# A two-layer relational graph network with residual and layer norm: the order of five small steps of VectorE in the second stage

**Profile.** One profiled execution on the slowest core, in us unless ns is written; L12 is line 12 of the kernel. 1 busy time (PEld: TensorE's weight loads), 2 busy tenths in 40 slices (PEclk: granted clock), 3 DMA queues, 4 the chain that ended last, 5 costly groups with the idle time before them and its releaser, 6 DMA issues.

```text
span 2688.5 us, 54276 instructions
## 1 busy us (share of the span) xinstructions
PE 2433.9 (91%) x14252; PEld 2012.4 (75%) x14252; DVE 2367.3 (88%) x5422; ACT 1785.8 (66%) x3948; POOL 1814.1 (67%) x1630
## 2 busy tenths in 40 slices
PE   0239999999999999999999999889999999999997
PEld 0028888888887878888888888677777777777775
DVE  4939999999998889999999999879999999999998
ACT  0029989989898889899998998634444444444443
POOL 2757777777776667777777777666666666666664
PEclk9969999999999999999999999999999999999999
DMA  5335666666666766666666566454444444444442
GB/s 86 92 103 181 186 185 186 188 181 184 188 185 174 169 172 186 183 183 191 181 185 185 184 189 183 145 143 139 136 138 135 137 136 134 133 131 130 122 116 58
DMA packets 231419, 419.78 MB, mean 156 GB/s; under 512 B 48884, under 2 KB 153460, under 8 KB 231004
## 3 DMA queue, kind: packets, MB, share of 16 engines
q1 hardware_dynamic: 176588, 315.35, 34.5%
q0 software_dynamic: 51200, 94.10, 18.5%
q10 hardware_dynamic: 3584, 9.83, 1.3%
HBM read 248.41 MB, written 181.85 MB: 160 GB/s over the span
## 4 chain that ended last, share of the span: by engine, by line
PE 32%; issue 28%; DVE 20%; ACT 10%; DMA 4%; POOL 3%; DVEq 2%; SPq 0%; ACTq 0%; POOLq 0%
PE psum L1035 10%; PE psum L1051 10%; DVE st_d L868 5%; ACT work L591 4%; PE psum L1019 3%; DVE st_e L985 3%; ACT xt_hi L575 3%; POOL onehot L459 3%; DVE work L908 2%; PE psum L1062 2%; DMA trow<-typ_slots 2%; PE psum L1045 2%; DVE work L895 2%; ACT work L574 2%; PE psum L1073 2%
## 5 line engine op out<-in xcount | busy, mean ns | idle before, releaser
L487 POOL TENSOR_TENSOR xt_lo<-work,xt_hi 128x512 fp32r<-128x512 f32 x392 | 502.0, 1300 | 303.2 <-ACT xt_hi L575 303.2
L908 DVE SCALAR_TENSOR_TENSOR work<-work,psum 128x1024 f32<-128x1024 f32 x400 | 486.3, 1216 | 10.9 <-issue 10.8
L914 DVE TENSOR_REDUCE work<-work 128x256 f32<-128x1024 f32 x400 | 486.3, 1216 | 7.0
L1051 PE MATMUL psum<-root_lo,ht_hi 128*128 128x256 f32 x1568 | 436.0, 278 | 0.0
L1051 PE MATMUL psum<-root_hi,ht_hi 128*128 128x256 f32 x1568 | 436.0, 278 | 0.0
L1051 PE MATMUL psum<-root_hi,ht_lo 128*128 128x256 f32 x1568 | 435.9, 278 | 0.0
L591 ACT ACTIVATE work<-work,nb_d,rs_d 128x256 f32<-128x256 f32 (+1 forms) x784 | 410.2, 614 | 1.3 <-DVE nb_d L887 1.3
L1155 PE MATMUL psum<-root_sb,work 128*128 128x256 f32 x1600 | 380.3, 381 | 0.8 <-ACT work L666 0.8
L474 POOL DMA_INDIRECT work<-agg,slot_ix x200 | 204.3, 1021 | 195.3 <-DVE work L959 186.0
L857 DVE TENSOR_TENSOR work<-psum,work 128x512 f32<-128x512 f32 x392 | 270.0, 689 | 67.0 <-PE psum L1051 41.3
L847 DVE SCALAR_TENSOR_TENSOR ht_lo<-psum,ht_hi 128x512 fp32r<-128x512 f32 x392 | 267.8, 683 | 56.5 <-ACT ht_hi L563 47.0
(11 more groups left out here) (124 smaller groups left out, 5339.0 us busy)
## 6 DMA issues: line engine op xcount, KB each, us to landing
work<-in_x SPq DMA_DIRECT2D x195, 512.0 KB, 5.8
out_y<-work SPq DMA_DIRECT2D x195, 512.0 KB
src_rows<-work SPq DMA_DIRECT2D x200, 128.0 KB, 4.0
agg<-work SPq DMA_DIRECT2D x200, 128.0 KB
work<-src_rows SPq DMA_DIRECT2D x200, 128.0 KB, 2.1
work<-agg SPq DMA_DIRECT2D x200, 128.0 KB, 2.0
trow<-typ_slots ACTq DMA_DIRECT2D x31, 240.0 KB, 3.0
work<-in_x,src_sb POOLq DMA_INDIRECT x200, 5.6
```

The lines of the kernel that those rows point to most:

```text
L487: nc.gpsimd.tensor_tensor(xt_lo[:, b, k, 0:4 * m], xt[:, k, 0:4 * m], xt_hi[:, b, k, 0:4 * m].bitcast(F32), ALU.subtract).then_inc(xt_spli ...
L908: nc.vector.scalar_tensor_tensor(out_ap, four, scalar, w_ap, op, ALU.mult).then_inc(e.prod, 1)
L914: nc.vector.tensor_reduce(msg[:, b, :].rearrange("p (b o) -> p o b", o=4), prod[:, b, :].rearrange("p (o b i) -> p o b i", o=4, i=4), AX.X ...
L1051: last = nc.tensor.matmul(psum[0:m, ZB, a * D:(a + 1) * D], part[:, j, t * m:(t + 1) * m], root[:, j, :], start=False, stop=(a == 1 and j ...
```

**Starting point.**

| what | value |
|---|---|
| median of 3 runs | 2679.16 us (2675.87 to 2681.4) |
| profiled execution | 2690.3 us, its span 2688.5 us |
| mean granted TensorE clock | 0.984 |
| TensorE matmuls busy | 2433.9 us, 91% |
| VectorE busy | 2367.3 us, 88% |
| ScalarE busy | 1785.8 us, 66% |
| GpSimd busy | 1814.1 us, 67% |

**Reference program.**

```python
def rgcn_layer(x, src, dst, edge_type, W, root, bias):
    out = x @ root + bias
    for r in range(16):                      # relations
        mask = edge_type == r
        s = segment_sum(x[src] * mask[:, None], dst, N)
        h = s / maximum(segment_sum(mask, dst, N), 1.0)[:, None]
        out += einsum('nbi,bio->nbo', h.reshape(N, 64, 4), W[r]).reshape(N, 256)
    return out

h = relu(rgcn_layer(x, src, dst, edge_type, W1, root1, bias1))
y = layernorm(x + rgcn_layer(h, src, dst, edge_type, W2, root2, bias2))
```

**Patch.** In the list of VectorE's steps for the second stage, `p_hidden` (the addition of layer 1's product) goes from behind `p_before_moments` (the waits for the statistics) to ahead of it, and `p_suffix` (the summing matrix) goes ahead of `p_moments`. How many slots each step lies behind stays as it was, and so does every other engine.

```diff
-            p_slots(dve, ((2, p_messages), (4, p_add_x), (2, p_sum), (4, p_statistics), (4, p_before_moments),
-                          (1, p_hidden), (4, p_moments), (1, p_suffix), (5, p_scale)))
+            p_slots(dve, ((2, p_messages), (4, p_add_x), (2, p_sum), (4, p_statistics), (1, p_hidden),
+                          (4, p_before_moments), (1, p_suffix), (4, p_moments), (5, p_scale)))
```

**Effect.** Run time went down by 2.9%.

The changed kernel takes 2601.84 us, the median of 4 runs (2599.98 to 2606.03), against 2680.14 us for the kernel before, also the median of 4 runs in the same comparison: a ratio of 0.9713, 95% interval 0.9696 to 0.973, or 78 us less. In a second comparison the same pair came to 2614.54 and 2689.33 us, 0.9731 (0.9711 to 0.9751).

What follows compares the result with a forecast made beforehand. VectorE was taken to pace the second stage at 4.53 us per chunk, with TensorE close behind at about 4.2 us. Counting 0.31 of 0.36 us over 200 chunks gave 62 us: 2679 - 62 = 2617 us, range 2603 to 2646.

Steps and rivals of the forecast that it cites:

- VectorE sets the pace of the second stage: Second stage: VectorE repeats every 4.53 us, its only regular pause of any size being ahead of the addition; TensorE stands behind it.
- The addition starts 0.36 us earlier, 0.29 us idle and the rest overlap: VectorE, second stage: addition starts near 2205.46 instead of 2205.82, saving 0.29 us idle plus about 0.08 us overlap.
- The wait is met before the addition ends, so that the pause doesn't move: VectorE: the 0.69 us addition covers the statistics' wait; the slower case, pause moving behind it, 2727 us, had 0.04 for slower.
- The later place of the moments costs nothing: VectorE: moments about 0.24 us later after the addition, still 0.1 us earlier on the clock; their ScalarE reader isn't on the path.
- TensorE clips the gain to 0.31 us: Second stage: TensorE alone could repeat in about 4.2 us, VectorE in 4.17, so 0.31 of the 0.36 us counts.
- the 0.29 us down to the statistics alone: VectorE, ahead of the addition of layer 1's product: the 0.29 us idle was attributed to the statistics themselves.

**Why the prediction was right on the cause, and missed a term of the size.**

The main cause of the measured outcome: in the second stage VectorE waited at once for the instruction that it had just issued, the statistics, and stood still between them and the next instruction, the addition of layer 1's product. The change put that addition, which doesn't need the statistics, ahead of the wait. The time from the start of the statistics to the start of the addition went from 0.70 to 0.34 us, and that from one statistics to the next from 4.53 to 4.15 us. Over 200 chunks 0.38 us make 76 us; the kernel went from 2680.14 to 2601.84 us, 78 us.

- **VectorE sets the pace of the second stage: right.** Apart from 0.48 us once in eight slots it had no other pause of this size, and what the change cut from it came off the time in full. With a further 0.12 us cut from each chunk (16 of 128 columns of the summing matrix computed), TensorE took over at 4.11 us and the stage became only 14.6 us shorter, the kernel 16 us, where VectorE alone would have given 24.
- **The addition starts 0.36 us earlier, 0.29 us idle and the rest overlap: right.** It was 0.36 us. With the addition moved alone, and the summing matrix left behind the moments, the kernel took 0.9732 of the time before; the whole change takes 0.9713 in one comparison and 0.9731 in the other.
- **The wait is met before the addition ends, so that the pause doesn't move: right.** No idle time stands ahead of the summing matrix in the changed kernel. It isn't the addition's own place that counts: with the summing matrix put into the pause instead, the addition stood 0.72 us behind the statistics as before, and still 46 us were gained, about the matrix's 0.24 us for each chunk.
- **The later place of the moments costs nothing: right.** They start 1.19 us after the statistics, where it was 1.31 us, and the kernel with the addition moved alone, in which they come earlier, is no faster.
- **TensorE clips the gain to 0.31 us: wrong, and this is the mis-sized term.** The prediction put TensorE's own repeat at about 4.2 us, from 3.75 us (layer 2 to the slot weights) and 0.43 us. The second number was right (0.44 measured). The first was read from slots in which layer 2 had to wait for its rows. It is 3.71 us in the changed kernel, and 3.68 us with the shortened summing matrix, where TensorE no longer waits for these rows. TensorE's own pace, seen there, is 4.11 us, below VectorE's 4.15. The 0.31 us don't follow from the prediction's own figures either: 4.53 down to 4.2 or 4.18 us leaves 0.33 to 0.35 us, 66 to 70 us in all. Nothing was clipped: 0.38 us came out of each chunk, the 0.36 us ahead of the addition and 0.02 us from the addition to the messages (1.23 to 1.21 us). The sum was 62 us where it should have been 76. The forecast of 2617 us was 15 us too high, and the measured 2601.84 us lies 1 us below the lower end of its range, 2603 to 2646 us, by less than the runs scatter (2599.98 to 2606.03); in the second comparison, with a slower kernel before, it is 2614.54 us.

What the prediction didn't see is what the pause is made of. It put the 0.29 us down to the statistics alone. In the trace VectorE's instruction queue takes up work 0.03 us after they end, and the rest is the queue: standing at the wait for the statistics, it hadn't yet done the waits for layer 1's product, the gathers and the transposes, and did them afterwards in three entries some 0.08 us apart. With the old order of work and the wait for the statistics put last of the waits, one entry was left, statistics to addition fell from 0.70 to 0.54 us, and the kernel took 25.7 us less. So of the 0.36 us about 0.16 us were the order of the waits. The other 0.20 us are 0.12 us of pause that stays with one entry, and 0.08 us of lost overlap. The changed kernel with one bare wait for the addition put right behind it took 48 us more: 0.15 us of idle and 0.08 us of lost overlap for each chunk.

The overlap agrees with the Trainium skill, page Perfetto Trace Analysis, section Per-engine timelines: the next instruction of VectorE may begin its prefetch when the one ahead has finished executing, which is before the write of that one is acknowledged, and the reported end is the acknowledgement. The trace shows 0.08 us of overlap where an instruction's waits are already met, and none at the addition of the kernel before, which had to wait.

**What to carry to other kernels.**

Where an engine waits on its own semaphore, look at what stands between the instruction that signals and the one that waits: if the gap there repeats in every slot of the engine that sets the pace, put work in that needs neither, as long as the gap or longer. If there is none, put the wait that comes last in time last in the code as well, so that the queue has done the others by then: here that alone was worth 25.7 us, a third of the whole gain. Look in the trace whether the queue has the waits in that order. Before counting what a neighbour engine will clip, measure its pace from steps in which it didn't wait, since a step that follows a wait can be longer than its own work.

**What the runs showed of the hardware.**

- A wait of VectorE for its instruction just ahead isn't one fixed cost; its pause grows with the entries of the queue that stand behind it. It was 0.035 us with none (reciprocal to shift), 0.12 us with one (the wait for the statistics put last), 0.15 us with one that does the matrix's register arithmetic (the wait put behind the addition), and 0.29 us with three (the kernel before). In start-to-start time, with the lost overlap, the last three are 0.20, 0.23 and 0.36 us. The three entries came some 0.08 us apart, each 0.02 to 0.05 us long.
- VectorE's queue ran well ahead where nothing held it: the entries for the addition's waits in the changed kernel were done by 2205.55 us, more than a microsecond before the addition (2206.67).
- The same instruction has a somewhat different length by what stands before it: the addition takes 691 ns behind the pause and 673 ns without it, the summing matrix 319 ns behind the moments and 342 ns right behind the addition. I have no cause for this from the runs; durations alone would have made the sum wrong by a few hundredths of a microsecond, where starts do not.
